# A three-layer graph GRU: second-layer states of eight groups turned by DVE and DRAM, and the residual added by a GpSimd DMA

**Trace summary.** The page is one execution under the profiler, slowest core; times in us unless marked ns, Lnnn a source line. Parts: engine busy times, 40 slices in busy tenths (PEclk is TensorE's granted clock), DMA queues, the critical chain, the costliest instruction groups (busy, mean ns, idle before and its releaser), DMA issues.

```text
span 246.0 us, 4684 instructions
## 1 busy us (share of the span) xinstructions
PE 231.0 (94%) x1471; PEld 119.8 (49%) x1471; DVE 202.5 (82%) x417; ACT 192.5 (78%) x325; POOL 163.4 (66%) x175
## 2 busy tenths in 40 slices
PE   7789899799999999999999999999999999999981
PEld 2344454344555555545455555554554555554530
DVE  2987798979997979797979989797969777694874
ACT  2687787798988888989889898889876776875651
POOL 1856798879696868686886968686748274353322
PEclk9999999999999999999999999999999999999998
DMA  6935230473856839394857565565646542600012
GB/s 232 324 98 170 86 103 29 91 166 77 168 185 150 195 89 206 94 198 98 172 131 135 146 112 171 81 190 73 165 73 147 109 106 47 127 22 21 0 47 85
DMA packets 79017, 30.27 MB, mean 123 GB/s; under 512 B 56848, under 2 KB 69264, under 8 KB 78992
## 3 DMA queue, kind: packets, MB, share of 16 engines
q1 hardware_dynamic: 78704, 29.37, 50.8%
q10 hardware_dynamic: 288, 0.59, 0.7%
HBM read 19.47 MB, written 10.49 MB: 122 GB/s over the span
## 4 chain that ended last, share of the span: by engine, by line
PE 76%; DVE 12%; issue 5%; ACT 3%; DMA 2%; POOL 1%; POOLq 1%; DVEq 0%; ACTq 0%
PE ps_r L337 7%; PE ps_z L341 7%; PE ps_z L338 7%; PE ps_r L341 7%; PE ps_r L338 7%; PE ps_z L337 7%; PE ps_u L381 4%; PE ps_n L337 4%; PE ps_u L382 4%; PE ps_n L426 4%; PE ps_n L424 4%; PE ps_n L425 4%; PE ps_n L341 4%; PE ps_n L338 4%; PE ps_turn L434 3%
## 5 line engine op out<-in xcount | busy, mean ns | idle before, releaser
L872 POOL TENSOR_TENSOR kept<-z_sb,state 128x512 f32<-128x512 f32 x48 | 61.1, 1273 | 60.6 <-ACT z_sb L520 53.2
L534 ACT ACTIVATE ps_n<-ps_n,w_hid_sb,back_scale 128x512 f32<-128x512 f32 x48 | 36.0, 751 | 36.2 <-PE ps_n L426 36.2
L709 DVE SCALAR_TENSOR_TENSOR ps_n<-z_sb,ps_n 128x512 f32<-128x512 f32 x48 | 33.1, 689 | 31.7 <-ACT ps_n L534 31.7
L520 ACT ACTIVATE z_sb<-ps_z,gate_bias,back_scale 128x512 f32<-128x512 f32 x48 | 37.3, 777 | 1.0 <-PE ps_z L341 1.0
L878 POOL TENSOR_TENSOR parts<-state,parts 128x512 f16<-128x512 f32 x32 | 37.0, 1157 | 0.3 <-ACT parts L546 0.2
L527 ACT ACTIVATE r_sb<-ps_r,gate_bias,back_scale 128x512 f32<-128x512 f32 x48 | 37.0, 771 | 0.0
L702 DVE SCALAR_TENSOR_TENSOR ps_n<-ps_n,bhn_scaled,r_sb 128x512 f32<-128x512 f32 x48 | 36.0, 750 | 0.0
L695 DVE SCALAR_TENSOR_TENSOR u<-ps_u,u 128x512 f16<-128x512 f32 x48 | 32.7, 682 | 0.7 <-ACT u L540 0.4
L540 ACT ACTIVATE u<-ps_u 128x512 f16<-128x512 f32 x48 | 28.8, 601 | 4.5 <-PE ps_u L382 4.5
L502 ACT ACTIVATE normed<-x_all,shift,inv_std 128x128 f32<-128x128 f32 x64 | 27.7, 497 | 4.9 <-POOL shift L852 4.9
L381 PE MATMUL ps_u<-adj_one,nodes 128*128 128x128 f16 x192 | 26.6, 219 | 3.0 <-DVE nodes L741 3.0
(11 more groups left out here) (104 smaller groups left out, 539.3 us busy)
## 6 DMA issues: line engine op xcount, KB each, us to landing
bounce<-flipped SPq DMA_DIRECT2D x96, 64.0 KB, 2.3
x_all<-in_x_n SPq DMA_DIRECT2D x16, 256.0 KB, 3.5
adj_int<-in_adj SPq DMA_DIRECT2D x16, 256.0 KB, 4.1
x_turned<-in_x_f SPq DMA_DIRECT2D x16, 256.0 KB, 3.5
out_h<-result SPq DMA_DIRECT2D x16, 256.0 KB, 2.8
nodes<-bounce SPq DMA_DIRECT2D x52, 64.0 KB, 3.2
parts<-bounce SPq DMA_DIRECT2D x11, 256.0 KB, 2.9
w_in_sb<-in_w_in ACTq DMA_DIRECT2D x1, 384.0 KB, 4.4
```

Source lines behind the costliest of these rows:

```text
L520: act.activation(z_sb[:, n % 2, :], ps_z[n % 2][:, :], ACT.Sigmoid, bias=gate_bias[:, Z:Z + 1], scale=back_scale[:, Z:Z + 1]).then_inc(s_z, 1)
L534: act.activation(bank[:, :], bank[:, :], ACT.Tanh, bias=bias_ih[:, NN:NN + 1], scale=back_scale[:, NN:NN + 1]).then_inc(s_tanh, 1)
L709: dve.scalar_tensor_tensor(out=ps_n[n % 2][:, :], in0=z_sb[:, n % 2, :], scalar=1.0, in1=ps_n[n % 2][:, :], op0=ALU.subtract, op1=ALU.mult ...
L872: pool.tensor_tensor(kept[:, n % 2, :], z_sb[:, n % 2, :], state[:, layer - 1, g % SLOTS, :], ALU.mult).then_inc(s_kept, 1)
```

**Starting point.**

- time, median of 3 runs: 247.91 us (247.52 to 248.33)
- the profiled execution's own time / its span: 247.77 us / 246.0 us
- granted TensorE clock, mean: 0.995 of full speed
- busy: TensorE, DVE, ScalarE, GpSimd: 231.0, 202.5, 192.5, 163.4 us (94, 82, 78, 66%)
- chain that ended last: TensorE, DVE, issue, ScalarE, DMA: 76, 12, 5, 3, 2%
- DMA queue 1: packets, MB, share of 16 engines: 78,704, 29.37, 50.8%
- packets under 512 B, of 79,017: 56,848

**Reference program.**

```python
h = jnp.maximum(_layernorm(x, axis=-1), 0.0)
A = (adj != 0).astype(x.dtype)
for i in range(3):
    m = jnp.einsum('bnd,de->bne', h, weight[i])
    aggr = jnp.einsum('bst,bsd->btd', A, m)
    h = _gru_cell(aggr, h, w_ih, w_hh, b_ih, b_hh)   # gates r, z, n; h = (1 - z) * n + z * h
return x + h
```

**Change tried.** The order of the items changes between group 7 and the end: layer 3 falls from three groups behind layer 1 to five groups behind it (for a while, two items of layer 1 stand two steps apart instead of three), and the tail interleaves the last items of layers 2 and 3. Layer-2 states of groups 5 to 12 then have 8 to 10 steps until they are needed; the new rule for `BOUNCED_STATES` turns these by a DVE block transpose and DRAM, as those of layer 1, in place of eight TensorE transposes and a ScalarE copy each. For groups 0 to 14, x is copied from its DRAM tensor into the output within DRAM, DVE no longer adds x, and GpSimd starts a DMA that adds the result onto the output. Group 15 keeps the addition on DVE and the store by SyncE.

```diff
+FAR = 7
 ORDER = ([(1, 0), (1, 1), (1, 2), (2, 0), (1, 3), (2, 1), (3, 0)]
-         + [i for g in range(4, GROUPS) for i in ((1, g), (2, g - 2), (3, g - 3))]
-         + [(2, GROUPS - 2), (2, GROUPS - 1)] + [(3, g) for g in range(GROUPS - 3, GROUPS)])
+         + [i for g in range(4, FAR) for i in ((1, g), (2, g - 2), (3, g - 3))]
+         + [(1, FAR), (2, FAR - 2), (1, FAR + 1), (2, FAR - 1), (3, FAR - 3), (1, FAR + 2), (2, FAR)]
+         + [i for g in range(FAR + 3, GROUPS) for i in ((1, g), (2, g - 2), (3, g - 5))]
+         + [(2, GROUPS - 2), (3, GROUPS - 5), (2, GROUPS - 1)] + [(3, g) for g in range(GROUPS - 4, GROUPS)])
...
-BOUNCED_STATES = [(1, g) for g in range(2, GROUPS - 1)]
+BOUNCED_STATES = [i for i in ORDER if i[0] < LAYERS and i[1] < GROUPS - 1 and AT[i[0] + 1, i[1]] - AT[i] > (5, 7)[i[0] - 1]]
...
-LOAD_X_TURNED = {g: 3 + g if g < SLOTS else AT[3, g - SLOTS] + 2 for g in range(GROUPS)}
+PLACE_X = {g: 3 + 2 * g for g in range(GROUPS)}
...
-            def load_x_turned(g):
-                wait_before(sp, s_with_x, g - SLOTS + 1)
-                sp.dma_start(x_turned[:, g % SLOTS, :], x_f[:, g, :]).then_inc(s_xt[g % SLOTS], 16)
+            def place_x(g):
+                if g == GROUPS - 1:
+                    sp.dma_start(x_last[:, :], x_f[:, g, :]).then_inc(s_xt[g % SLOTS], 16)
+                else:
+                    sp.dma_start(out[:, g, :], x_f[:, g, :]).then_inc(s_xt[g % SLOTS], 16)
...
+                elif g < GROUPS - 1:
+                    wait_before(dve, s_store[g % SLOTS], g // SLOTS * 16)
+                    dve.scalar_tensor_tensor(out=result[:, g % SLOTS, :], in0=kept[:, n % 2, :], scalar=1.0 / H_SCALE,
+                                             in1=ps_n[n % 2][:, :], op0=ALU.mult, op1=ALU.subtract).then_inc(s_state, 1)
...
-                    if b1[0] == LAYERS:
+                    if b1 == (LAYERS, GROUPS - 1):
                         with_x(b1)
...
+            def add_result(g):
+                pool.wait_ge(s_state, done(LAYERS, g))
+                pool.wait_ge(s_xt[g % SLOTS], (g // SLOTS + 1) * 16)
+                pool.dma_start(out[:, g, :], result[:, g % SLOTS, :], accum_op=ALU.add).then_inc(s_store[g % SLOTS], 16)
...
                 if b1 is not None:
                     kept_part(b1)
+                if b2 is not None and b2[0] == LAYERS and b2[1] < GROUPS - 1:
+                    add_result(b2[1])
```

More of the change, by code:

```diff
@@ L119, in build @@
         x_all = sb("x_all", [P, X_SLOTS, N], F32)
-        x_turned = sb("x_turned", [P, SLOTS, N], F32)
+        x_last = sb("x_last", [P, N], F32)
         result = sb("result", [P, SLOTS, N], F32)
@@ L168, in build @@
         kept = sb("kept", [P, 2, N], F32)
-        s_win, s_whid = sem("s_win"), sem("s_whid")
+        s_win, s_whid, s_last = sem("s_win"), sem("s_whid"), sem("s_last")
         s_x = [sem(f"s_x{i}") for i in range(X_SLOTS)]
@@ L304, in read_back, with store_last @@
                                  ).then_inc(landed(what)[0], 16)
-            def store(g):
+            def store_last():
+                g = GROUPS - 1
                 sp.wait_ge(s_state, done(LAYERS, g))
-                sp.dma_start(out[:, g, :], result[:, g % SLOTS, :]).then_inc(s_store[g % SLOTS], 16)
+                sp.dma_start(out[:, g, :], result[:, g % SLOTS, :]).then_inc(s_last, 16)
             def step(m, back):
@@ L312, in step @@
                     read_back(what)
-                if back[2] is not None and back[2][0] == LAYERS:
-                    store(back[2][1])
+                if back[2] == (LAYERS, GROUPS - 1):
+                    store_last()
                 for what in at_step(FLIP, m):
@@ L320, in step @@
                     load_adj(g)
-                for g in at_step(LOAD_X_TURNED, m):
-                    load_x_turned(g)
+                for g in at_step(PLACE_X, m):
+                    place_x(g)
             for g in range(SLOTS):
@@ L328, in _ @@
             for i in range(SLOTS):
-                sp.wait_ge(s_store[i], GROUPS // SLOTS * 16)
+                sp.wait_ge(s_store[i], len(range(i, GROUPS - 1, SLOTS)) * 16)
+            sp.wait_ge(s_last, 16)
         @block.tensor
@@ L721, in new_state @@
                                              in1=kept[:, n % 2, :], op0=ALU.mult, op1=ALU.add).then_inc(s_state, 1)
+                elif g < GROUPS - 1:
+                    wait_before(dve, s_store[g % SLOTS], g // SLOTS * 16)
+                    dve.scalar_tensor_tensor(out=result[:, g % SLOTS, :], in0=kept[:, n % 2, :], scalar=1.0 / H_SCALE,
+                                             in1=ps_n[n % 2][:, :], op0=ALU.mult, op1=ALU.subtract).then_inc(s_state, 1)
                 else:
-                    dve.wait_ge(s_with_x, g + 1)
+                    dve.wait_ge(s_with_x, 1)
                     wait_before(dve, s_store[g % SLOTS], g // SLOTS * 16)
@@ L733, in with_x @@
                 dve.wait_ge(s_xt[g % SLOTS], (g // SLOTS + 1) * 16)
-                dve.scalar_tensor_tensor(out=t, in0=t, scalar=1.0 / H_SCALE, in1=x_turned[:, g % SLOTS, :],
+                dve.scalar_tensor_tensor(out=t, in0=t, scalar=1.0 / H_SCALE, in1=x_last[:, :],
                                          op0=ALU.mult, op1=ALU.add).then_inc(s_with_x, 1)
```

**Predicted.** The prediction took TensorE to bound the kernel from about 60 us and summed 247.9 - 3.6 - 0.7 + 1.8 - 0.5 + 0.4 = 245.3 us, with a range of 242.8 to 249.0.

**Outcome.** Run time went up by 16.8%.

The changed kernel takes 290.10 us (median of 4 runs, 287.40 to 290.53), against 247.81 us for the kernel before beside it (4 runs): a ratio of 1.1675, 95% interval 1.1637 to 1.1713. It is 42.3 us slower. The profiled execution took 289.84 us, its span is 288.0 us.

What follows compares the result with a forecast made beforehand.

Steps and rivals of the forecast that it cites:

- eight turns fewer: Middle stretches, TensorE: eight layer-2 turns of 0.45 us leave its path, saving 3.6 us while it stays fed.
- a round trip was costed as one DVE transpose: Per three items, DVE loses one addition of x (0.76 us), gains one block transpose (1.23 us): about 0.5 us more.
- The DMA engines as the strongest way to the other side: Engines, at 0.66, take eight more round trips; late read-backs cost TensorE about 1 us each: 251 us; chance of slower 0.20.
- three overfull steps: Where layer-1 items stand two steps apart, DVE work costs TensorE some 0.6 us three times, 1.8 us in all.
- The tail: End of the kernel: turned states no longer needed three steps after they are made, saving 0.7 us of copy waits.
- The stretch from 40 to 60 us: There TensorE lost 2.4 us with DVE at 17.97; the missing additions of x gain about 0.5 us.
- The last adding DMA: Kernel's end: it starts earlier than the last store but takes longer by a software-made descriptor, costing 0.4 us.

**Why the prediction was wrong.**

**The main cause.** SyncE's single in-order DMA queue became the bound, and beside the adding DMAs and copies its issues took longer. Every second-layer state turned through DRAM costs SyncE four writes, a wait until they have landed, and four reads; the change added one such round trip to every three items in the middle of the kernel. In one period of three items there SyncE issued for 14.35 of 18.40 us, where in one before it had issued for 7.39 of 12.91 us. So read-backs came late, and not the added ones but those that the kernel had before, which now stood behind them: TensorE waited 29.3 us for these, and the lower clock after most of the waits lengthened its busy time by another 12.3 us, together 41.6 of the 42.0 us of longer span. With the eight round trips alone undone the kernel took 254.3 us, not 290.1 us.

That the queue counts by itself, at the same bytes, is shown by three runs on the changed kernel. With the second-layer reads issued one step later, the same transfers, the kernel took 280.7 us; with them handed to ScalarE, also a step later, 275.9 us, with TensorE's waits for read-backs down from 29.3 to 7.2 us; and going from four writes and four long reads of each second-layer state to one of each, at the same bytes, brought the time from 270.7 to 262.7 us.

That the queue is not all of it is shown by two more. With the addition of x left on DVE, and so more DMAs for SyncE to issue but no adding DMAs and no copies within DRAM, the kernel took 276.3 us; a set of four reads took SyncE 2.65 us on average, not 3.09 us. And reading the second layer in pieces of 512 bytes in place of 64, with as many DMAs, took 270.7 us (this kernel and the one with one transfer each leave out the rearranging of the columns, so they serve for timing only). The Trainium skill, "DMA: Bandwidth & Descriptors", section "Specifications", puts the least transfer for line rate at 512 bytes. The run agrees as far as it goes: 19.4 us less, with 130.1 us of all 16 engines' time on SyncE's queue in place of 146.0 us. The same page of the Trainium skill, section "Issuing engines are not separate DMA queues", says that all issuers share the same 16 engines and that several issuers save only the time to start a DMA, "usually small relative to the DMA itself". The first half fits the run with ScalarE, in which the engines were busy for 0.90 of the time from 140 to 180 us, more than in any other run. The second does not fit here: four reads took SyncE 2.34 us to issue at best, where a read landed 3.2 us (median) after its issue, and issuing filled 14.35 of 18.40 us.

**Point by point.**

- *TensorE bounds the kernel from 60 us, and eight turns fewer save 8 x 0.45 = 3.6 us.* The 64 transposes are gone, but the saving holds only while TensorE stays fed, and it did not. The prediction made that a condition; nothing in its sum tested it against the DMA queue.
- *The step that failed: a round trip was costed as one DVE transpose (1.23 us against 0.76 us for the addition of x).* Its eight DMAs and its landing wait on SyncE had no term. In three items of the kernel before, four writes took SyncE 1.74 and 1.78 us, four reads 2.35 us, with about 1.8 us of waiting between: 6 us for each added round trip. Of the 5.5 us for which SyncE stood still in those three items, 3.6 us were waits for landing, which nothing behind them in the queue can fill; 1.9 us were free. By these rows three items would take SyncE 12.9 - 1.9 + 6 = 17 us where TensorE needs 13.0, eight times over some 32 us: an estimate, but it shows that the direction was within reach of the trace.
- *The DMA engines as the strongest way to the other side: eight waits of 1 us, 251 us.* Late read-backs were right as the symptom, with far too small a size: twelve waits for DMA, 29.3 us, and the clock behind them. The cause named was the engines, not the queue that issues, and the late read-backs were not the eight new ones.
- *DVE: three overfull steps of 0.6 us, 1.8 us in all.* With the new order alone TensorE waited for DVE three times, 2.9 us in all, and the kernel took 3.9 us more; but the two longest of these waits, 1.5 and 1.2 us, lie ahead of the place where items of layer 1 stand two steps apart. In the changed kernel, where DVE no longer adds x, TensorE has one wait of this kind, 0.6 us.
- *The tail: 0.7 us from copies no longer waited for.* The waits for DVE's copies fell from 3.0 to 2.0 us.
- *The stretch from 40 to 60 us: 0.5 us from the missing additions.* TensorE's busy time there went from 17.64 to 17.78 us, so next to nothing.
- *The last adding DMA: 0.4 us.* In the changed kernel SyncE's last wait, 0.8 us, is for its own store, so the adding DMA had landed by then. In the middle the adding DMAs and the copies did cost, for which the sum had no term: 290.1 against 276.3 us with the addition left on DVE.

**What stays open.** How the loss splits between the time of issuing and the engines' own time for small pieces: long pieces shorten both. And why the adding DMAs and copies within DRAM cost 14 us beside the eight new round trips, but 2.6 us without them. They lengthen SyncE's sets of four reads in either case (from 2.65 to 3.09 us with the new round trips, from 2.75 to 3.48 us without), so it may be that only a queue with no time to spare passes this on; that was not isolated, nor which of the two does it.

**What to carry to other kernels.**

Before work is moved from an engine to DMA, lay out the queue that will issue it as one more engine: its issue times, its waits for landing and its gaps, for one period of the loop, beside the period of the bound. Then look at what stands behind the new transfers in that queue: here the late ones were the old ones with little room. A queue that seems idle for 40% may be waiting for landings, which cannot be filled unless its order is changed. Late DMA can then cost a bound TensorE twice, by the wait and by the clock after it.

**What the runs showed of the hardware.**

- In the changed kernel, four reads of 64 KB in pieces of 64 bytes took SyncE 2.34 us to issue at best, and 4.1 to 4.8 us in the longest six sets, during which the 16 DMA engines' busy share was 0.68 or more; during the sets of up to 2.4 us it was 0.45 to 0.52, and once 0.71. With the second layer read in pieces of 512 bytes, such a set took 1.77 to 2.33 us. A single read of short pieces took up to 2.67 us.
- Issued by ScalarE, such reads held up its compute program: 23.6 us for eight sets of four.
- After seven of TensorE's twelve waits for DMA, 5 to 11 matmuls of 512 columns started 0.43 us apart in place of 0.22 us; around the longest, of 4.29 us, the granted clock was 0.66 (142 to 152 us).
- The adding DMAs took 9.5% of the time of 16 engines for 3.93 MB, or 27 us; queue 1 took 146.0 us for 29.64 MB, 19 us for as many bytes, small pieces included.
